# The last step of a memory scan: its passes in a row, and the retrieval in front of it finished behind them

## The edit

In the last step VectorE runs the four pieces of the scan one after the other, and only then the norm of the step in front (`retrieve_norm(r - 1)`); its lower half and its residual addition move behind the step, among the hidden blocks. On TensorE the transposes of the step in front move behind the first pair's `retrieve_x(RLAST, (0,))`, and its `combine` behind `retrieve_vals(RLAST)`; `hidden_half(1, 1, 1)` moves behind the second pair's `retrieve_x`, and `retrieve_vT(RLAST)` behind `hidden_half(1, 0, 0)`. ScalarE's list and VectorE's list behind the step are put in the matching order.

```diff
 # ScalarE
-                if r >= 1:
+                if 1 <= r < RLAST:
                     retrieve_vT(r - 1)
...
             silu_gate(0, 1)
+            retrieve_vT(RLAST - 1)
+            retrieve_x(RLAST)
             ups_out(1, 1)
-            retrieve_x(RLAST)
+            retrieve_sq(RLAST)
+            square_hidden(0, 0)
+            square_hidden(0, 1)
             silu_gate(1, 1)
-            square_hidden(0, 0)
-            retrieve_sq(RLAST)
-            square_hidden(0, 1)
             turn(("end", OWN - 2))
             silu_gate(1, 0)
+            retrieve_vT(RLAST)
             ups_out(1, 0)
             ups_out(2, 1)
-            retrieve_vT(RLAST)
 # VectorE
                 if r >= 1:
                     retrieve_squares(r - 1)
+                if n == LAST:
+                    for pair in range(2):
+                        scan(n, hg, pair, range(CPT))
+                    retrieve_norm(r - 1)
+                    break
                 scan(n, hg, 0, (0,))
...
             go(h00, 1)
-            by_turns(tokens, h01, h00, steps=3)
-            go(h01, 1)
-            by_turns(h00, h01, steps=1)
-            go(h00, 1)
+            retrieve_low(RLAST - 1)
+            by_turns(h01, h00, steps=3)
+            by_turns(h01, h00, steps=1)
             retrieve_squares(RLAST)
             by_turns(h01, h00, steps=1)
+            residual(RLAST - 1)
+            by_turns(h01, h00, steps=1)
+            retrieve_norm(RLAST)
+            by_turns(h01, h00, steps=1)
             go(h01, 1)
-            retrieve_norm(RLAST)
-            by_turns(h00, h01, steps=1)
             go(h11, 1)
             retrieve_low(RLAST)
 # TensorE
-                if r >= 1:
+                if 1 <= r < RLAST:
                     retrieve_vT(r - 1)
...
-                if r >= 1:
+                if 1 <= r < RLAST:
                     combine(r - 1)
...
             retrieve_x(RLAST, (0,))
+            retrieve_vT(RLAST - 1)
+            retrieve_x(RLAST, (1,))
             hidden_half(1, 1, 1)
-            retrieve_x(RLAST, (1,))
+            retrieve_vals(RLAST)
+            combine(RLAST - 1)
             hidden_half(1, 1, 0)
-            retrieve_vals(RLAST)
             pe.wait_ge(dve_res, RLAST)
             turn(("end", OWN - 2))
             hidden_half(1, 0, 0)
+            retrieve_vT(RLAST)
             hidden_half(1, 0, 1)
             hidden_half(2, 1, 1)
-            retrieve_vT(RLAST)
             hidden_half(2, 1, 0)
             pe.wait_ge(turn_act, len(TURNS) + 1)
             combine(RLAST)
```

## What the kernel has to compute

```python
grads = jax.vmap(jax.grad(chunk_loss), ...)(mem_ws, keys, lr, values)   # per chunk and head
momentum = _assoc_scan(gm, -grads)           # m = gm * m + surprise, over the chunks
updates = _assoc_scan(gd, momentum)          # u = gd * u + m
w0 = mem_w0 + updates[0]; w1 = mem_w1 + updates[1]
x = jnp.einsum('bhncd,bhnde->bhnce', q, w0)                    # retrieval
vals = jnp.einsum('bhncd,bhnde->bhnce', jax.nn.silu(x), w1)    # its values
vals = _rmsnorm(vals) * (mh_gamma + 1.0) * gate
out = vals @ w_combine
...
x = _layernorm(x + out)
# feed-forward: hidden = silu(fp4(x) @ fp4(w_gate).T) * (fp4(x) @ fp4(w_up).T); then fp4(hidden) @ fp4(w_down).T
x = _layernorm(x + ffn(x))
```

## Where the time went without the edit

| | before |
|---|---|
| time, median of 3 runs | 290.55 us (290.07 to 290.94) |
| the profiled execution's own time | 290.05 us |
| its span, slowest core (7) | 288.3 us |
| spans of the cores | 286.1 to 288.3 us |
| busy: PE / DVE / ACT / POOL | 95% / 80% / 44% / 37% of the span |
| chain that ended last: PE / DVE | 69% / 19% |

### One profiled run, no edit

The page is one execution under the profiler, slowest core; times in us unless marked ns, Lnnn a source line. Parts: engine busy times, 40 slices in busy tenths (PEclk is TensorE's granted clock), DMA queues, the critical chain, the costliest instruction groups (busy, mean ns, idle before and its releaser), DMA issues.

```text
span 288.3 us, 5439 instructions; the slowest of 8 cores (286.1 to 288.3 us)
## 1 busy us (share of the span) xinstructions
PE 273.1 (95%) x2035; PEld 237.9 (83%) x2035; DVE 231.2 (80%) x518; ACT 127.4 (44%) x322; POOL 107.8 (37%) x135
## 2 busy tenths in 40 slices
PE   5999989999999999989999999999999999997993
PEld 5897969999989899877989889998889896774662
DVE  0648998797768784798979989798965979899985
ACT  2575454854582450625253342616334242525430
POOL 3182765155145020133534526174341526320112
PEclk9999999999999999999999999999999999999999
DMA  6899420000000000000000000000000000000002
GB/s 150 180 297 271 169 72 1 2 0 2 0 0 2 0 1 2 1 2 0 2 0 2 1 2 0 2 0 2 1 2 0 2 2 0 0 5 0 0 0 73
DMA packets 8249, 9.03 MB, mean 31 GB/s; under 512 B 1888, under 2 KB 6688, under 8 KB 8224
## 3 DMA queue, kind: packets, MB, share of 16 engines
q1 hardware_dynamic: 8224, 8.69, 10.8%
HBM read 8.17 MB, written 0.52 MB: 30 GB/s over the span
## 4 chain that ended last, share of the span: by engine, by line
PE 69%; DVE 19%; issue 5%; ACT 3%; DMA 2%; POOL 1%; POOLq 0%; SPq 0%; DVEq 0%; ACTq 0%
PE bank L1279 18%; PE bank L1342 9%; PE bank L1306 5%; PE bank L1363 5%; PE bank L1410 5%; PE bank L1318 4%; PE bank L1312 4%; PE bank L1375 4%; PE bank L1426 3%; PE bank L1398 3%; PE bank L1384 3%; PE bank L1355 2%; DMA W<-L_attn_w_kv 2%; DVE U L1038 1%; PE bank L1241 1%
## 5 line engine op out<-in xcount | busy, mean ns | idle before, releaser
L434 POOL TENSOR_TENSOR W<-U,w 128x512 f32<-128x512 f32 x32 | 41.3, 1290 | 29.6 <-DVE U L1038 29.5
L1038 DVE SCALAR_TENSOR_TENSOR U<-U,gates,mom 128x256 f32<-128x256 f32 x64 | 31.4, 531 | 0.0
L1025 DVE SCALAR_TENSOR_TENSOR mom<-mom,gates,bank 128x256 f32<-128x256 f32 x64 | 27.6, 472 | 1.2 <-PE bank L1410 1.2
L1279 PE MATMUL bank<-wkv_high,cur_high 128*128 128x512 f32 x64 | 28.0, 437 | 0.5 <-DVE cur_low L821 0.4
L416 POOL TENSOR_TENSOR vrs<-vss,neghalf 128x4 f32<-128x4 f32 x8 | 8.3, 1042 | 45.3 <-DVE vss L913 45.3
L1279 PE MATMUL bank<-wkv_low,cur_high 128*128 128x512 f32 x64 | 25.3, 395 | 0.0
L1279 PE MATMUL bank<-wkv_high,cur_low 128*128 128x512 f32 x64 | 25.3, 395 | 0.0
L1426 PE MATMUL bank<-wgu,raw_gate 128*128 128x320 f32 (+1 forms) x64 | 20.7, 464 | 0.6 <-ACT raw_gate L601 0.6
L400 POOL CAST cur_high<-yT 128x256 fp32r<-128x256 f32 x11 | 5.9, 541 | 40.4 <-PE bank L1279 28.3
L1312 PE MATMUL bank<-w,turned 128*128 128x128 f32 x128 | 17.3, 278 | 0.0
L1318 PE MATMUL bank<-w1T,turned 128*128 128x128 f32 x128 | 17.3, 278 | 0.0
(11 more groups left out here) (200 smaller groups left out, 721.4 us busy)
## 6 DMA issues: line engine op xcount, KB each, us to landing
W<-L_attn_w_kv SPq DMA_DIRECT2D x2, 512.0 KB, 8.6
mom<-L_attn_w_combine SPq DMA_DIRECT2D x1, 1024.0 KB, 13.2
wq<-L_attn_w_q SPq DMA_DIRECT2D x1, 1024.0 KB, 14.4
raw_down<-L_ffn_w_down SPq DMA_DIRECT2D x1, 704.0 KB, 10.5
raw_gate<-L_ffn_w_gate SPq DMA_DIRECT2D x1, 640.0 KB, 8.9
raw_up<-L_ffn_w_up SPq DMA_DIRECT2D x1, 640.0 KB, 8.4
W<-L_attn_w_kv SPq DMA_DIRECT2D x2, 256.0 KB, 4.2
wgu<-window SPq DMA_DIRECT2D x1, 512.0 KB, 7.6
```

The costliest lines, as they stand in the source:

```text
L434: nc.gpsimd.tensor_tensor(W_v[:, h:h + 2, c, :], u, w01[:, None, :].broadcast_to([P, 2, 2 * DH]), ALU.add).then_inc(pool_W, 1)
L1025: nc.vector.scalar_tensor_tensor(out=mom_v[:, h, :], in0=mom_v[:, h, :], scalar=gates_v[:, h, chunk:chunk + 1], in1=dW_bank[pair][c][:, e ...
L1038: nc.vector.scalar_tensor_tensor(out=u_new, in0=u_old, scalar=gates_v[:, H + h, chunk:chunk + 1], in1=mom_v[:, h, :], op0=ALU.mult, op1=AL ...
L1279: ins = mm(dst[:, :], cur_v[load % 2][x][:, k, :], w[y][:, k, c0:c0 + GW], start=(k == 0 and j == 0), stop=(stop and k == KD - 1 and j == ...
```

## A guess before measuring

TensorE, almost level with VectorE, was taken to bound the kernel up to the last combination. Idling of 1.1 us against 0.31 saved put its addition 0.6 us later: 290.55 + 0.6 = 291.15, predicted 291.1 us, range 290.1 to 292.2.

## Measured

Slower: a run takes 1.2% more time than it did.

The changed kernel takes 294.25 us (median of four runs; one of these, at 328.87 us with a disturbed die, is left out of the ratio; the others took 292.95 to 294.36). The ratio to the kernel before is 1.0115, 95% interval 1.0083 to 1.0147, or 3.3 us more.

A forecast was written before the change was run, and what follows sets the result against it.

The forecast's parts named there:

- likeliest no measurable change: Whole kernel: chance 0.49 of a time within 0.3%, against 0.15 faster and 0.36 slower.
- TensorE bounds the stretch up to the last combination: TensorE, 238.54 to 257.83 us before: one idle stretch of 0.31 us; after the change the last combination ends near 258.5.
- the residual addition behind it on VectorE sets the end: VectorE adds the last combination at 258.00 us before; nearly all its remaining work follows, so a 0.6 us later start delays the end.
- over a microsecond: VectorE, in front of the addition of the last combination: its forecast waiting time there after the change.
- four pieces of 1.6 us: VectorE's eight pairs of scan passes, closed up from 237.77 us, end near 244.15 instead of 245.83.
- 0.5 us for the norm: TensorE idles 0.5 us before its transposes, which the norm moved behind the scan frees near 244.95 us.
- 0.3 for the last addition: TensorE idles 0.3 us before the second pair's retrieval, waiting for GpSimd's last addition, 1.3 to 1.5 us from 244.25.
- 0.2 for the residual addition of the step in front: TensorE: the combination moved behind the values adds a wait of some 0.2 us for the first addition.
- the 0.31 of before: TensorE's one idle stretch before the change, 0.31 us waiting for the norm; forecast to go.
- the 1.1 that the forecast counted: TensorE's new idling in total, 1.1 us, set against the 0.31 us that goes.
- 0.6: VectorE's addition of the last combination starts 0.6 us later; this was added to 290.55 us.

## Review

### Why the prediction was wrong

The forecast was 291.1 us, likeliest no measurable change; the kernel came out 3.3 us (1.15%) slower, outside the range of 290.1 to 292.2.

The main cause: with the scan's passes in a row, three of the four pairs of update passes run while GpSimd adds the start weights of the piece in front, and take 1.32 us instead of 0.88. The last addition, which TensorE needs for the last retrieval's second head pair, then comes too late for the work left ahead of that retrieval: TensorE idles 1.6 us where it had idled 0.3, and on six of eight cores its clock then falls to the lower level. With all the additions of that step cut to a few columns (most of its weights not renewed) the changed kernel took 0.9983 of the time before (0.9959 to 1.0007), while the same cut in the kernel before changed nothing (1.0008).

Step by step:

- *TensorE bounds the stretch up to the last combination, and the residual addition behind it on VectorE sets the end.* This held: from the last step's first hidden half to that addition (the stretch) the cores took 19.46 us before and 21.40 or more after, VectorE waited 1.49 us in front of it (forecast: over a microsecond), and from it to the end of the span the slowest core took 30.2 us after and 30.3 before.
- *VectorE's scan, its norm and other work moved out from between, closes up to four pieces of 1.6 us and ends 1.7 us earlier.* This is the step that failed first. The first piece took 1.6 us, the other three 2.03, and the whole scan 7.77 us, where the forecast had 6.4 and the kernel before, with the other work in between, took 8.06. The 1.6 us had been read from pieces that had the norm, the lower half or the residual in between, which read PSUM and ran beside an addition unharmed (0.68 us for the norm in both kernels); taking them out put the update passes, whose two inputs both lie in SBUF, beside the additions. With the first three additions alone cut, the stretch fell from 21.40 to 20.04 us: 1.36 us of stalls. The Trainium skill says in "GPSIMD Engine Reference", § 8 Key points, that GpSimd shares its SBUF interfaces with VectorE, with contention for VectorE's instructions that have two SBUF inputs; the trace agrees, with 1.32 us against 0.88.
- *TensorE's waits: 0.5 us for the norm, 0.3 for the last addition, 0.2 for the residual addition of the step in front, less the 0.31 of before.* The three terms come to 1.0 us and not to the 1.1 that the forecast counted, and less 0.31 to 0.69, of which it carried 0.6 into the time. Measured were 0.74 us for the norm, 0.18 for the last addition and none for the residual, and 0.68 for the scan's last momentum pass in front of the first pair's retrieval, a wait that the forecast did not have. Idle time grew by 1.3 us and the stretch by 1.94, with TensorE's busy time up by 0.64 for the same work. The wait for the norm, the largest in the forecast, is not a cost of its own: with the norm put back between the first two pieces TensorE's transposes waited no more, the second pair's retrieval waited 1.39 us instead, and the kernel took 1.0139 of the time before.
- *Nothing was said of TensorE's clock.* This is a term that was left out. Behind the idle stretches the granted clock stood at half its upper level for most of 4 us on core 5: a hidden half took 2.45 us instead of 1.30, and the stretch grew by 1.64 us on five cores and by 3.03 on one. With ten useless transposes filling the waits the clock held on all eight cores and the kernel took 1.0069 (1.0045 to 1.0092) instead of 1.0115, though nothing came earlier. Since the slowest core sets the time, it is enough that some cores fall.

The two together give the outcome: a stretch longer by 1.94 us is 0.67% of 290.4 us, about what the kernel with the filled waits lost (0.69%); the rest, from 1.0069 to 1.0115 or some 1.3 us, is the clock. Of the 1.94 us, 1.36 are the stalls behind the first three additions, 0.41 the last addition's own length, and the cause of 0.17 stays open. Why cores 2 and 3 kept their clock with the same waits is open.

### What to carry to other kernels

Before putting passes of VectorE in a row, look at what GpSimd does beside each of them: an operation between them that reads PSUM may be no delay but the time in which the other engine's work passes unharmed. A duration read from a spaced sequence doesn't hold for the closed-up one if what lies beside it changes. And where work is taken from ahead of a wait on a busy TensorE, count the idle time twice: as waiting, and as a fall of the clock behind it on the core that then ends last.

### What the runs showed of the hardware

- VectorE operations with both inputs in SBUF stretch when they start while a GpSimd addition of 128x512 runs: a product of 128x384 took 1.24 us instead of 0.55, a pair of 128x256 update passes 1.32 instead of 0.88. Operations with one operand in PSUM kept their times beside the same additions (momentum pair 0.86 us, norm 0.68). The additions kept theirs (1.27 us) beside all of these; the last one before the change, which started at 245.91 us with a product already running, took 1.51. No run moved an operand from one memory to the other with all else equal, so that the place of the operands decides is read from which operations stretched.
- With a single SBUF input it went both ways. In the kernel before (core 7, additions of 1.27 us from 227.89, 231.06 and 239.53 us), a statistics pass inside an addition kept its time, while the pass that normalizes a tile took 1.35 us instead of 0.41 (at 260.40 us, with no addition beside it). The momentum pair, with one operand in PSUM, kept its time; the last line is the two products beside the last addition.

```profile
228.18 0.43 DVE L938 BATCH_NORM_STATS2 bst<-x 128x6 f32<-128x256 f32 x1
231.12 1.35 DVE L947 TENSOR_SCALAR x<-x,ymv,yrs 128x256 f32<-128x256 f32 x1
239.98 0.85 DVE L1025 SCALAR_TENSOR_TENSOR mom<-mom,gates,bank 128x256 f32<-128x256 f32 x2
245.75 2.02 DVE L1157 TENSOR_TENSOR yT<-kk,a 128x384 f32<-128x384 f32 x2
```

- Three idle stretches of TensorE of 0.68, 0.74 and 0.18 us, with short work between them, were followed by half the clock on six of eight cores. The core whose clock was down longest lost 3.03 us to it, more than all the waiting. The sum of idle time alone does not tell where it falls: with the norm put back (2.06 us idle) it fell on two of eight cores in the profiled execution, with one hidden half put back (1.37 us) on none.
